# Inverse norms in seven VectorE operations: products by tensor_reduce over three planes, polynomials written three times, and reordered waits

## The diff under test

The eight operations of an inverse norm become seven. The floor is written to three equal planes at once (48 elements from 16 read three times), the guess and each linear polynomial likewise, and the products of three planes are taken by tensor_reduce with multiplication: x·y·y, then e·p·p, then y·p·q. The constants change with the formula. VectorE's order of work is kept, with step 7 left out. In several places the order of the waits ahead of an instruction is changed on all engines; what is waited for is the same.

```diff
-GUESS = float(0x5F3759DF)
-ROOT_GAIN, ROOT_LIN = 0.7235379246925455, -1.6798719568517044
-ROOT_MIX, ROOT_QUAD, ROOT_ONE = -0.36323204596763903, 2.224270821015178, 2.462998437868363
-ROOT_STEPS = 8
+GUESS = 1595932672.0
+ROOT_ONE, ROOT_LIN = 1.681909441947937, -0.7039461135864258
+LAST_ONE, LAST_LIN = 1.5000003576278687, -0.5000000596046448
+ROOT_STEPS = 7
+ROOT_PLANES = 8
...
-        floored = sb("floored", [P, 2, 2 * CHEADS])
-        root = sb("root", [P, 2, 2 * CHEADS])
-        root_h = sb("root_h", [P, 2, 2 * CHEADS])
-        root_p = sb("root_p", [P, 2, 2 * CHEADS])
+        root = sb("root", [P, 2, ROOT_PLANES, 2 * CHEADS])
...
             def add_keys(u, h):
                 if live(u):
+                    pool.wait_ge(k_rotated_sin[h], u + 1)
                     pool.wait_ge(rotated_cos[K][h], u + 1)
-                    pool.wait_ge(k_rotated_sin[h], u + 1)
                     nc.gpsimd.tensor_tensor(rcos[:, h, K], rcos[:, h, K], rsin[:, h, K], ALU.add).then_inc(k_added[h], 1)
 
             def norm_keys(u, h):
                 if live(u):
+                    pool.wait_ge(root_step[h], (u + 1) * ROOT_STEPS)
                     pool.wait_ge(k_added[h], u + 1)
-                    pool.wait_ge(root_step[h], (u + 1) * ROOT_STEPS)
                     wait_unit_before(pool, k_turned[h], u)
                     nc.gpsimd.tensor_tensor(heads(qkr[:, h, K]), heads(rcos[:, h, K]),
                                             by_head(of_one(rnorm[:, h], K)), ALU.mult).then_inc(k_ready[h], 1)
...
             def square(u, h, i):
                 if live(u):
+                    if i == K:
+                        act.wait_ge(k_rotated_sin[h], u + 1)
+                        act.wait_ge(rotated_cos[K][h], u + 1)
                     act.wait_ge(proj_done[i][h], u + 1)
                     wait_unit_before(act, summed[h], u)
-                    if i == K:
-                        act.wait_ge(rotated_cos[K][h], u + 1)
-                        act.wait_ge(k_rotated_sin[h], u + 1)
                     nc.scalar.activation(sq[:, h, i], proj_bank[i][:, :], ACT.Square).then_inc(squared[i][h], 1)
...
-            def root_step_of(k, x, y, h, p, out):
-
+            def three(plane):
+
+                return plane.rearrange("p (o d) -> p o d", o=1).broadcast_to([P, 3, 2 * CHEADS])
+
+            def root_step_of(k, h):
+
+                planes = root[:, h]
+
+                def flat(first):
+                    return planes[:, first:first + 3].rearrange("p k d -> p (k d)")
+
+                def product(first, last, step, out):
+                    return nc.vector.tensor_reduce(out, planes[:, first:last + 1:step].rearrange("p k d -> p d k"), AX.X, ALU.mult)
+
+                if k == 0:
+                    return nc.vector.tensor_scalar(flat(0), three(ssum[:, h]), NORM_FLOOR, None, ALU.max)
                 if k == 1:
-                    return nc.vector.tensor_scalar(y.bitcast(I32), x.bitcast(I32), -0.5, GUESS, ALU.mult, ALU.add)
+                    return nc.vector.tensor_scalar(flat(1).bitcast(I32), three(planes[:, 0]).bitcast(I32), -0.5, GUESS,
+                                                   ALU.mult, ALU.add)
                 if k == 2:
-                    return nc.vector.tensor_tensor(h, x, y, ALU.mult)
+                    return product(0, 2, 1, planes[:, 4])
                 if k == 3:
-                    return nc.vector.scalar_tensor_tensor(h, h, ROOT_GAIN, y, ALU.mult, ALU.mult)
+                    return nc.vector.tensor_scalar(flat(5), three(planes[:, 4]), ROOT_LIN, ROOT_ONE, ALU.mult, ALU.add)
                 if k == 4:
-                    return nc.vector.scalar_tensor_tensor(p, h, ROOT_LIN, h, ALU.add, ALU.mult)
+                    return product(4, 6, 1, planes[:, 7])
                 if k == 5:
-                    return nc.vector.scalar_tensor_tensor(h, h, ROOT_MIX, p, ALU.mult, ALU.add)
-                if k == 6:
-                    return nc.vector.scalar_tensor_tensor(p, p, ROOT_QUAD, h, ALU.add, ALU.mult)
-                return nc.vector.scalar_tensor_tensor(out, p, ROOT_ONE, y, ALU.add, ALU.mult)
+                    return nc.vector.tensor_scalar(flat(0), three(planes[:, 7]), LAST_LIN, LAST_ONE, ALU.mult, ALU.add)
+                return product(1, 5, 2, rnorm[:, h])
 
             def sum_squares(u, h):
                 if live(u):
-                    for i in (K, Q):
+                    for i in (Q, K):
                         dve.wait_ge(squared[i][h], u + 1)
                     wait_unit_before(dve, root_step[h], u * ROOT_STEPS)
...
                         dve.wait_ge(summed[h], u + 1)
                         wait_unit_before(dve, q_ready[h], u)
                         wait_unit_before(dve, k_ready[h], u)
-                        nc.vector.tensor_scalar(floored[:, h], ssum[:, h], NORM_FLOOR, None,
-                                                ALU.max).then_inc(root_step[h], 1)
                     else:
                         dve.wait_ge(root_step[h], u * ROOT_STEPS + k)
-                        root_step_of(k, floored[:, h], root[:, h], root_h[:, h], root_p[:, h],
-                                     rnorm[:, h]).then_inc(root_step[h], 1)
+                    root_step_of(k, h).then_inc(root_step[h], 1)
...
             def gated(u, f):
                 if live(u):
+                    dve.wait_ge(gate_ready, u * NF + f + 1)
                     dve.wait_ge(values_scaled, u + 1)
-                    dve.wait_ge(gate_ready, u * NF + f + 1)
                     dve.wait_ge(value_bias_ready, layer(u) + 1)
...
                 inverse_norms(s, 0, (3,))
                 normalise(s - 1, 1)
                 rotate_cos(s, 1, K)
-                inverse_norms(s, 0, (4, 5, 6, 7))
+                inverse_norms(s, 0, (4, 5, 6))
                 rotate_sin(s, 1)
                 rotate_cos(s, 1, Q)
                 add_attention(s - 1)
@@ -1186,7 +1191,7 @@
                 variance_eps(s - 1)
                 inverse_norms(s, 1, (1, 2, 3, 4, 5))
                 add_folded(s - 1, 1)
-                inverse_norms(s, 1, (6, 7))
+                inverse_norms(s, 1, (6,))
                 spread_out(s - 1)
...
             def project(u, h, i, after):
 
                 if live(u):
+                    projection_read(*after)
                     pe.wait_ge(x_ready, u + 1)
                     pe.wait_ge(loaded_wqkv[layer(u) % 2][i][h], 16 * (layer(u) // 2 + 1))
-                    projection_read(*after)
                     nc.tensor.matmul(proj_bank[h if i == V else i][:, :], x_attn[:, tokens(u)],
                                      wqkv[:, layer(u) % 2, h, i], start=True, stop=True).then_inc(proj_done[i][h], 1)
...
                 t = u % TILES
+                if h == 1:
+                    pe.wait_ge(k2_ready[1], (u + 1) * 2)
                 pe.wait_ge(qT_ready[h], u + 1)
-                pe.wait_ge(k2_ready[h], (u + 1) * 2)
+                if h == 0:
+                    pe.wait_ge(k2_ready[0], (u + 1) * 2)
...
             def project_out(u, h):
                 if live(u):
+                    pe.wait_ge(oT_ready[h], u + 1)
                     if h == 0:
 
                         at_least(pe, h_ready, u * NF)
                         pe.wait_ge(acc_ready, 1)
                         pe.wait_ge(loaded_wo[layer(u) % 2], 2 * 16 * (layer(u) // 2 + 1))
```

More of the change, by code:

```diff
@@ L456, in add_queries @@
                 if live(u):
+                    pool.wait_ge(q_rotated_sin[h], u + 1)
                     pool.wait_ge(rotated_cos[Q][h], u + 1)
-                    pool.wait_ge(q_rotated_sin[h], u + 1)
                     nc.gpsimd.tensor_tensor(rcos[:, h, Q], rcos[:, h, Q], rsin[:, h, Q], ALU.add).then_inc(q_added[h], 1)
@@ L840, in rotate_cos @@
                     if i == Q:
+                        dve.wait_ge(q_copied[h], u + 1)
                         dve.wait_ge(squared[Q][h], u + 1)
-                        dve.wait_ge(q_copied[h], u + 1)
                     else:
@@ L946, in scale_gates @@
                 if live(u):
+                    dve.wait_ge(spread_ready, u + 1)
                     dve.wait_ge(gates_done, u + 1)
-                    dve.wait_ge(spread_ready, u + 1)
                     wait_unit_before(dve, h_ready, u * NF)
@@ L1073, in _ @@
             inverse_norms(0, 1, (2,))
-            inverse_norms(0, 0, (7,))
             inverse_norms(0, 1, (3,))
@@ L1078, in _ @@
             rotate_cos(1, 0, K)
-            inverse_norms(0, 1, (6, 7))
+            inverse_norms(0, 1, (6,))
             rotate_sin(1, 0)
@@ L1102, in _ @@
             normalise(0, 1)
-            inverse_norms(1, 0, (7,))
             rotate_cos(1, 1, Q)
@@ L1115, in _ @@
             scale_gates(0)
-            inverse_norms(1, 1, (7,))
             scale_values(0)
@@ L1140, in _ @@
             rotate_cos(2, 1, K)
-            inverse_norms(2, 0, (4, 5, 6, 7))
+            inverse_norms(2, 0, (4, 5, 6))
             rotate_sin(2, 1)
@@ L1148, in _ @@
             variance_eps(1)
```

(14 more changed lines are left out.)

## The computation

```python
def l2norm(t):
    return t / jnp.maximum(jnp.linalg.norm(t, axis=-1, keepdims=True), 1e-12)

def attn_layer(x, Wqkv, qs, ksc, Wo):          # 16 heads of 64, window 32
    q, k, v = jnp.split(x @ Wqkv, 3, -1)       # each split into heads
    q = l2norm(q) * qs
    k = l2norm(k) * ksc
    q = q * cos * scale + rotate_half(q) * sin * scale
    k = k * cos / scale + rotate_half(k) * sin / scale
    out = local_attention(q, k, v)             # softmax over 64 keys per window
    return out @ Wo

def ffn_layer(x, g, bln, W1, b1, W2, b2):
    xn = (x - mu) / jnp.sqrt(var + 1e-05) * g + bln
    a, gate = jnp.split(xn @ W1 + b1, 2, -1)
    return a * gelu(gate) @ W2 + b2

for i in range(6):
    x = attn_layer(shift_tokens(x), ...) + x
    x = ffn_layer(shift_tokens(x), ...) + x
```

## Where the time went without the edit

| | before |
|---|---|
| median of 3 runs | 273.56 us (273.19 to 275.26) |
| profiled execution, its own time | 273.13 us |
| its span, slowest core | 271.2 us (cores 270.1 to 271.2) |
| TensorE busy | 253.7 us (94%) |
| VectorE busy | 231.4 us (85%), 585 instructions |
| ScalarE busy | 192.5 us (71%) |
| GpSimd busy | 162.9 us (60%) |
| granted TensorE clock | 1.0 on all cores |

### One profiled run, no edit

The page is one execution under the profiler, slowest core; times in us unless marked ns, Lnnn a source line. Parts: engine busy times, 40 slices in busy tenths (PEclk is TensorE's granted clock), DMA queues, the critical chain, the costliest instruction groups (busy, mean ns, idle before and its releaser), DMA issues.

```text
span 271.2 us, 7671 instructions; the slowest of 8 cores (270.1 to 271.2 us)
## 1 busy us (share of the span) xinstructions
PE 253.7 (94%) x2646; PEld 176.7 (65%) x2646; DVE 231.4 (85%) x585; ACT 192.5 (71%) x354; POOL 162.9 (60%) x182
## 2 busy tenths in 40 slices
PE   8979899998999999999999999999999999998785
PEld 8735676576676577576667667567567567566564
DVE  5798988998998998998998998998998998897624
ACT  6758578588588588588578578678678677678532
POOL 6779393586386387387387377378378377457000
PEclk9999999999999999999999999999999999999999
DMA  6944625805624714723824634823733712303200
GB/s 151 281 147 109 163 84 127 193 17 126 148 80 98 191 49 112 172 69 86 180 73 99 162 92 93 167 75 79 174 101 82 201 56 69 89 4 74 66 10 12
DMA packets 18039, 29.58 MB, mean 109 GB/s; under 512 B 3024, under 2 KB 5328, under 8 KB 18000
## 3 DMA queue, kind: packets, MB, share of 16 engines
q1 hardware_dynamic: 17712, 28.95, 43.1%
q10 hardware_dynamic: 288, 0.13, 0.2%
HBM read 17.14 MB, written 0.13 MB: 64 GB/s over the span
## 4 chain that ended last, share of the span: by engine, by line
PE 58%; DVE 12%; issue 6%; ACT 5%; POOL 3%; ACTq 0%; DVEq 0%; POOLq 0%
PE proj L1324 21%; PE turn L1310 12%; PE mix L1403 8%; PE ffn L1425 7%; PE score L1371 4%; PE score L1358 2%; ACT gate L636 2%; DVE gate L951 2%; POOL rcos L436 1%; DVE hT L977 1%; POOL qkr L443 1%; DVE root L816 1%; DVE peak L879 1%; PE stats L1434 1%; ACT L630 1%
## 5 line engine op out<-in xcount | busy, mean ns | idle before, releaser
L1324 PE MATMUL proj<-wqkv,x_attn 128*128 128x512 f32 x144 | 76.7, 617 | 2.0 <-ACT sq L560 0.5
L436 POOL TENSOR_TENSOR rcos<-rcos,rsin 128x512 f32<-128x512 f32 x24 | 30.5, 1272 | 27.6 <-DVE rsin L857 21.3
L452 POOL TENSOR_TENSOR rsin<-q_raw,tables 128x512 f32<-128x512 f32 x24 | 30.5, 1271 | 22.3 <-ACT q_raw L567 22.3
L459 POOL TENSOR_TENSOR rcos<-rcos,rsin 128x512 f32<-128x512 f32 x24 | 30.5, 1272 | 14.3 <-DVE root_h L820 11.3
L560 ACT ACTIVATE sq<-proj 128x512 f32<-128x512 f32 x48 | 28.2, 599 | 11.4 <-PE proj L1324 6.8
L848 DVE TENSOR_TENSOR rcos<-proj,tables 128x512 f32<-128x512 f32 x48 | 33.0, 688 | 3.6 <-ACT sq L560 2.1
L1310 PE MATMUL turn<-ident,qkr 128*128 128x128 f32 x192 | 30.1, 280 | 2.1 <-POOL qkr L443 0.9
L834 DVE TENSOR_REDUCE ssum<-sq 128x16 f32<-128x1024 f32 x24 | 29.2, 1217 | 3.0 <-ACT sq L560 2.7
L466 POOL TENSOR_TENSOR qkr<-rcos,rnorm 128x512 f32<-128x512 f32 x24 | 25.0, 1043 | 10.5 <-issue 8.4
L1403 PEld LDWEIGHTS mix<-v,pT 128*32 128x32 f32 x768 | 19.8, 109 | 17.5 <-ACT pT L610 10.3
L443 POOL TENSOR_TENSOR qkr<-rcos,rnorm 128x512 f32<-128x512 f32 x24 | 25.0, 1042 | 10.1 <-issue 7.4
(11 more groups left out here) (118 smaller groups left out, 482.9 us busy)
## 6 DMA issues: line engine op xcount, KB each, us to landing
wqkv<-in_Wqkv_dram SPq DMA_DIRECT2D x36, 256.0 KB, 5.2
v<-vn SPq DMA_DIRECT2D x72, 128.0 KB, 2.4
wo<-in_Wo_dram SPq DMA_DIRECT2D x12, 256.0 KB, 5.2
v<-vn SPq DMA_DIRECT2D x36, 64.0 KB, 2.0
w<-in_W_dram SPq DMA_DIRECT2D x6, 342.0 KB, 5.7
w<-in_W_dram SPq DMA_DIRECT2D x6, 192.0 KB, 6.0
rotary<-in_rotary_dram SPq DMA_DIRECT2D x2, 160.0 KB, 6.5
rotary<-in_rotary_dram SPq DMA_DIRECT2D x2, 128.0 KB, 4.8
```

The lines of the kernel that those rows point to most:

```text
L436: nc.gpsimd.tensor_tensor(rcos[:, h, K], rcos[:, h, K], rsin[:, h, K], ALU.add).then_inc(k_added[h], 1)
L452: nc.gpsimd.tensor_tensor(halves(rsin[:, h, Q]), halves(q_raw[:, h])[:, :, ::-1, :], rotary_table(u, Q, 1), ALU.mult).then_inc(q_rotated_s ...
L459: nc.gpsimd.tensor_tensor(rcos[:, h, Q], rcos[:, h, Q], rsin[:, h, Q], ALU.add).then_inc(q_added[h], 1)
L1324: nc.tensor.matmul(proj_bank[h if i == V else i][:, :], x_attn[:, tokens(u)], wqkv[:, layer(u) % 2, h, i], start=True, stop=True).then_inc ...
```

## On the chip

Run time went down by 0.63%.

| | before | after |
|---|---|---|
| median of 10 runs | 273.66 us (272.88 to 275.26) | 271.76 us (271.22 to 273.75) |
| ratio of the times | | 0.9937, 95% interval 0.9907 to 0.9966 |
| profiled execution, its own time | 273.13 us | 272.95 us |
| span of the cores | 270.1 to 271.2 us | 268.4 to 271.2 us |
| VectorE busy, slowest core | 231.4 us | 223.3 us |

The change is a gain of 0.6%. A "steady stage" is taken here from the trace, as the time from one of VectorE's additions of epsilon (`veps`, one per unit) to the next, the median over eight periods of all eight cores; the "last period" is the one between the last two additions, the median of the cores. "The eight periods together" is their sum on each core, again the median of the cores: a single long period shows in it and does not show in the steady stage.

The account below looks back on a forecast made before the run. TensorE was taken to bound the kernel. Per stage, +0.10 (wider operations), +0.05 (being held), -0.15 (tie breaking) and -0.05 (waits) gave -0.05 us, times eleven -0.6 us: 273.0 us, range 270.3 to 275.8.

Parts of the forecast that it names:

- the waits of all engines: Ahead of instructions on all engines: naming the later signal first was claimed to gain 0 to 0.1 us per stage.
- TensorE bounds the stage, and 0.7 us per stage is the most to be won: TensorE in a steady stage: busy 19.78 of 20.50 us, so only about 0.7 us per stage can be won.
- The chain through the second norm sets TensorE's wait: TensorE's idle time sits right behind the stage's second inverse norm; the change acts just ahead, before GpSimd scales the queries.
- The tie to GpSimd may break and give 0.3 us per stage: VectorE's tensor_scalar seems to wait for GpSimd's scaling; tripled reading may free it, winning about 0.3 us per stage, half a chance.
- The case against me: Four tensor_scalar steps each held up by GpSimd, 0.3 us per stage on TensorE, 276.5 us; slower by over 1%: 0.16.
- the 289 ns that I gave for the tensor_scalar steps: VectorE's tensor_scalar steps in the inverse norm were said to average 289 ns, against 171 ns for the others.
- the bad case: The strongest way to the other side: four tensor_scalar steps held up by GpSimd, 0.3 us per stage, time 276.5 us.
- VectorE's total stays where it was: VectorE's total was claimed unchanged, as wider operations use up what the removed operation of an inverse norm saves.
- the wider operations: Inverse norm on VectorE: seven steps with 48 elements take 1.75 us against 1.65 us for eight, +0.10 us per stage.

## Looking back

### Why the prediction was right, and where its steps were wrong

The forecast was 273.0 us within 270.3 to 275.8 us, no change of over 1%; measured were 271.76 us against 273.66 us, a ratio of 0.9937 (0.9907 to 0.9966). Time and direction hold; the reasons mostly do not, and the gain is three times the 0.6 us that I had summed up. That the time fell into the range is owed more to its width than to the terms of the sum.

**The main cause.** It is the order of the waits on GpSimd, ScalarE and VectorE, next to the seven operations. The seven operations alone left the time as it was (ratio 0.9996); with the waits of these three engines reordered as well it went to 0.9931, which is the whole gain. I had put the waits of all engines at 0 to 0.1 us per stage. A steady stage (one unit, the median over the middle units of all cores) fell from 20.50 to 20.20 us: the seven operations alone took it to 20.45 us, those waits to 20.35 us, and TensorE's waits to 20.20 us. Of 0.30 us per stage, then, 0.05 us is the norm's and 0.25 us the waits'.

The waits need the seven operations, however. With the eight old operations the same three engines' waits gave a stage of 20.41 us and yet a ratio of only 0.9983 (0.9947 to 1.0019). On each of the eight cores the floor, the first operation of a norm, was there once held up for 1.0 us while GpSimd scaled, VectorE's next operation came late, and TensorE idled 0.97 us for it; on three cores this happened twice. The eight steady periods together took 164.17 us, against 162.69 us with seven operations, where the floor never took over 0.21 us. The traces show this; no run changed the floor alone under these waits.

What a reordered wait does is seen at a hand-over: of several waits ahead of an instruction, all but the first named are put in an instruction of their own, of 51 ns on TensorE's queue, as the trace's lines show it. With the signal that comes last named first, the projection started 0.06 us after the rotation that frees its bank, where it was 0.15 us before (medians of 43 and 55 hand-overs). By that, the 0.25 us of a stage would be about three such hand-overs in a row on the path that sets it; this is my estimate, and they were not followed one by one.

**TensorE bounds the stage, and 0.7 us per stage is the most to be won.** This holds as a bound: the stage lost 0.30 us. But I put the idle time down to the second inverse norm, and that is the step that failed.

**The chain through the second norm sets TensorE's wait.** It did not, to any worth. The norm got shorter: GpSimd's scaling of the queries starts 1.55 us after VectorE's addition of epsilon, which marks a stage, where it was 1.92 us, and with the seven operations alone GpSimd scaled the keys 0.3 us sooner in the steady stages. ScalarE however copied them to SBUF only 0.03 us sooner (6.34 us after the addition of epsilon, not 6.37), since its exponentials came first, and those at the time of before. The next engine in the chain had its own queue to work off, so the gain became slack. I had read that GpSimd waited for the norm, and not whether what follows GpSimd waited for GpSimd.

**The tie to GpSimd may break and give 0.3 us per stage.** I had read that a small tensor_scalar ends only when GpSimd's scaling does, and gave half a chance that the tripled reading frees it. The first half was right. The second was wrong for the steady stage, and I had not seen that the tie can cost far more in a single one. VectorE's small operations were held up while GpSimd worked, and are no longer. The guess, a norm's second operation, took 0.45 us in a steady stage and now 0.19 us, and ran beside GpSimd's scaling. The case against me, four tensor_scalar steps each held up, did not come: none of them took over 0.21 us. With only the floor and the guess written wide in the kernel of eight operations the hold went (280 and 289 ns to 197 and 196 ns on average), and the stage was 20.56 us, no shorter. With the guess reading its three planes in a row in the kernel of seven operations it came back (266 ns for the same 48 elements), and the stage stayed at 20.19 us. So the hold is a matter of the form. Its worth is about nothing in a steady stage and 1.0 us where it falls on the floor ahead of TensorE's next work, as told above. Two numbers of this part were off: the 289 ns that I gave for the tensor_scalar steps is the guess alone (the floor averaged 280 ns), and 0.3 us on eleven stages is 3.3 us, so that the bad case would be 276.9 us and not 276.5.

**VectorE's total stays where it was.** I had priced the wider operations as costing what the removed one saves. Wrong: it fell from 231.4 to 223.3 us. I set the new forms against the undisturbed time of the old ones, 171 ns. But the eight old operations averaged 289, 280, 234, 217, 199, 193, 175 and 171 ns, 1.76 us per norm, since not only the two tensor_scalar steps were held but now and then those with two tensors too (one took 966 ns). The seven new ones take 1.41 us, and none was held. Over 24 norms that is 8.3 us, most of it off the path that sets the end, as the whole time fell by 1.9 us.

The Trainium skill, in "SBUF — State Buffer", section "Who interferes with whom", says that VectorE shares a pair of SBUF ports with GpSimd as an exclusive lock, taken by VectorE's operations in a two-port mode or with two SBUF inputs, and never by tensor_reduce on this chip. This case's traces agree: tensor_reduce never took over 214 ns in an inverse norm, the forms with two SBUF inputs up to 966 ns. "VectorE: DVE Perf Modes" of the Trainium skill, section "Mode 2×_2P — use both read ports for one tensor", wants the outermost dimensions of source and destination both even, or odd and equal; a source of 3 by 16 with a destination of 48 is neither, and that form took 198 ns, a source of 48 with a destination of 48 took 266 ns.

**What I did not foresee: part of the gain is given back by late transfers.** The last period grew from 18.45 to 19.27 us. With TensorE's old waits it was 18.35 to 18.46 us in every kernel, with its new ones 19.27 to 19.54 us. There the mixing (probabilities times values, on TensorE) waited for a transfer of values that landed 3.6 us after its issue, where it took 2.0 us before. In 29 of the 32 cores with TensorE's new waits the mixing was late, together with a load of code that had moved to within 1.3 us after the last of these transfers was issued, while in the 40 cores with the old ones it came 2.3 us or more after. Over all traces the 352 transfers of values that took over 3 us all had such a load beside them. That the load of code delays the transfer, and why other waits move it, was not tried and stays open; that the late mixing comes with TensorE's waits is shown. It is not confined to the last unit: with the seven operations and TensorE's waits alone, one steady period took 23.84 us on the slowest core of the trace, where the mixing began 3.9 us after its probabilities, and that kernel was slower than before (ratio 1.0046). By this, TensorE's reordered waits were worth nothing in the end: 0.9937 with them, 0.9931 without.

The Trainium skill, "Runtime: NRT & Kernel Launch", section "Instruction fetch mechanics", states that code is fetched in blocks of 16 KiB over a DMA queue by the engine's sequencer; the trace has the queue's packets at this size (22 packets, 0.36 MB), and shows that the place of such a block in time can differ between kernels of the same instructions.

The sum, by periods: the eight steady ones together fell by 2.0 us (164.06 to 162.07), less than eight times 0.30 us, as some single ones were longer; the tenth fell by 0.3 us (21.31 to 21.01), the first by 0.2 us, the last grew by 0.8 us; that is -1.7 us, against 1.9 us measured.

### What to carry to other kernels

Before pricing a shorter chain, follow it one engine further than the wait that it ends: here GpSimd moved up by 0.3 us, and ScalarE's own queue kept the next step where it was. A diff that also reorders waits has to be priced hand-over by hand-over on the path; here that was 0.25 of 0.30 us per stage, and it is best to name first the wait that ends last. A VectorE form that is held up by GpSimd shows as a mean far above its fastest instances; compare a new form with that mean, and then ask whether the path notices. Ask it of every stage: a median over stages hid one long stage of 1.0 us, about half of the gain.

### What the runs showed of the hardware that I had not expected

- A tensor_scalar of 48 elements read as one plane three times took 198 ns and was never held by GpSimd; read as 48 in a row it took 266 ns on average.
- A tensor_scalar of 16 elements, on average 0.28 us in the kernel before, took over 1.0 us in some stages beside GpSimd's scaling and held TensorE up for 0.97 us.
- A tensor_reduce with multiplication over three planes to 16 elements took 205 ns, and its longest instance 214 ns.
- Waits beyond the first named ahead of an instruction are an instruction of their own in the trace, 51 ns on TensorE's queue; with the latest signal named first one kind of hand-over took 0.06 us, not 0.15 us.
- A transfer of values took 3.6 us from issue to landing next to a load of code, and 2.0 us away from it, in otherwise like places of two kernels.
